# A retention layer with routed experts: heads scaled ahead of the shared product's addition, two biases added to residual rows by GpSimd

## What was changed

The heads' scaling (`normed`) moves ahead of `take_shared` in VectorE's program. The two bias additions leave TensorE: the matmuls with `bias_o` go, and GpSimd adds `bo` and `bs2`, now held as float32 on all partitions, to the residual rows in SBUF. It adds `bo` to row i at the start of slot i, and `bs2` to row t-1 there too; VectorE waits for each before its own addition to that row. The loading of the two biases changes to match.

```diff
-            bias_o = sa("bias_o", [P, 512], BF16)
+            bias_o = sa("bias_o", [P, 2, D])
...
+            for k, src in enumerate((bo, bs2)):
+                sp.dma_start(bias_o[:, k, :], src.partition_broadcast(P)).then_inc(q["bias_in"], 16)
...
-            sp.wait_ge(q["part_out"], 48)
-            sp.dma_start(bias_o[0:3, :].rearrange("k (a n) -> k a n", a=2), bias_parts[:, E:E + 2, :])\
-                .then_inc(q["bias_in"], 16)
...
                     for m in range(4):
                         for x in range(2):
-                            pe.matmul(bank[0][half(x), 0:D], gated[:, m, half(at(m, x))], wo[:, m, :],
-                                      start=(m == 0), stop=False)
-                    for x in range(2):
-                        mm = pe.matmul(bank[0][half(x), 0:D], ones_bf[:, half(x)], bias_o[:, 0:D], start=False, stop=True)
+                            mm = pe.matmul(bank[0][half(x), 0:D], gated[:, m, half(at(m, x))], wo[:, m, :],
+                                           start=(m == 0), stop=(m == 3))
                     mm.then_inc(q["wo_ready"], 1)
...
                 for k in range(2):
-                    pe.matmul(bank[2][:, 0:D], sh_hT[:, k, :], ws2_sb[:, k, :], start=(k == 0), stop=False)
-                mm = pe.matmul(bank[2][:, 0:D], ones_bf[:, :], bias_o[:, D:512], start=False, stop=True)
+                    mm = pe.matmul(bank[2][:, 0:D], sh_hT[:, k, :], ws2_sb[:, k, :], start=(k == 0), stop=(k == 1))
...
-            pe.wait_ge(q["bias_in"], 16)
...
-                if before:
-                    take_shared(t - 1, u - 2, route, route is not None and u == COUNTS_AT % B)
                 if tail:
                     dve.wait_ge(q["gn_pow_ready"], t + 1)
...
                                       .broadcast_to([P, 4, 4, VD]), ALU.mult).then_inc(q["normed_ready"], 1)
+                if before:
+                    take_shared(t - 1, u - 2, route, route is not None and u == COUNTS_AT % B)
...
                     dve.wait_ge(q["wo_ready"], t + 1)
+                    dve.wait_ge(q["bo_added"], t + 1)
                     dve.tensor_tensor(row(t), bank[0][:, 0:D], row(t), ALU.add).then_inc(q["wo_taken"], 1)
...
+                dve.wait_ge(q["bs2_added"], t + 1)
                 y = dve.tensor_tensor(row(t), bank[2][:, 0:D], row(t), ALU.add)
...
             def slot(i, u, scatters=(), head=True, tail=True):
                 t = i - 1
                 last = isinstance(i, int) and i == NCH - 1
+                if tail and some(t):
+                    add_bias(t - 1, 1, q["xn2_ready"], q["bs2_added"])
+                if head:
+                    add_bias(i, 0, q["xn_ready"], q["bo_added"])
                 for c, b in scatters:
                     scatter(c, b)
...
+            def add_bias(i, k, free, done):
+
+                pool.wait_ge(free, i + 1)
+                pool.tensor_tensor(stream[:, i, :], stream[:, i, :], bias_o[:, k, :], ALU.add).then_inc(done, 1)
...
+            pool.wait_ge(q["bias_in"], 32)
             slot(0, 0, tail=False)
...
+            add_bias(NCH - 1, 1, q["xn2_ready"], q["bs2_added"])
```

More of the change, by code:

```diff
@@ L112, in build @@
     y_rows = nc.dram_tensor("y_rows", [ROWS + 4 * E * P, D], F32, kind="Internal").ap()
-    bias_parts = nc.dram_tensor("bias_parts", [3, E + 2, D], BF16, kind="Internal").ap()
+    bias_parts = nc.dram_tensor("bias_parts", [3, E, D], BF16, kind="Internal").ap()
     with ExitStack() as ctx:
@@ L227, in build @@
         group_lt = cst[:, C_LT:C_LT + G * G].rearrange("p (g k) -> p g k", g=G)
-        names = """const_in rot_in x_in wqkv_in wg_in w_in b_in expert_in brow_in part_out bias_in be_in
+        names = """const_in rot_in x_in wqkv_in wg_in w_in b_in expert_in brow_in part_out bias_in be_in bo_added bs2_added
             setup_step parts_ready setup_dve setup_pool
@@ L253, in build @@
                        for a in range(2))
-        brows = squares[0:E + 2, :, :].rearrange("p a n -> p (a n)")[:, 0:D]
-        bres = normed[0:E + 2, 0:D]
-        bpart = gate_silu[0:E + 2, :, :, :].rearrange("p a m n -> p (a m n)").bitcast(BF16)[:, 0:3 * D]\
+        brows = squares[0:E, :, :].rearrange("p a n -> p (a n)")[:, 0:D]
+        bres = normed[0:E, 0:D]
+        bpart = gate_silu[0:E, :, :, :].rearrange("p a m n -> p (a m n)").bitcast(BF16)[:, 0:3 * D]\
             .rearrange("p (k n) -> p k n", k=3)
@@ L312, in _ @@
             sp.dma_start(stream[:, 0:B, :], by_pos[0]).then_inc(q["x_in"], 16)
-            for dst, src in ((brows[0:E, :], be2), (brows[E:E + 1, :], bo.rearrange("(a n) -> a n", a=1)),
-                             (brows[E + 1:E + 2, :], bs2.rearrange("(a n) -> a n", a=1))):
-                sp.dma_start(dst, src).then_inc(q["brow_in"], 16)
+            sp.dma_start(brows, be2).then_inc(q["brow_in"], 16)
+            for k, src in enumerate((bo, bs2)):
+                sp.dma_start(bias_o[:, k, :], src.partition_broadcast(P)).then_inc(q["bias_in"], 16)
             for dst, src in ((bs_col[:, 0:2], bs1), (bs_col[:, 2:4], bs3)):
@@ L867, in _ @@
         def _(dve):
-            dve.wait_ge(q["brow_in"], 48)
+            dve.wait_ge(q["brow_in"], 16)
             n = [0]
@@ L876, in then @@
                 dve.wait_ge(q["setup_step"], n[0])
-            dve.memset(bias_o[:, :], 0.0)
             then(dve.tensor_copy(bpart[:, 0, :], brows))
```

## The computation

```python
# attention (retention): 16 heads, key width 16, value width 32
q, k, v, g = x @ Wq + bq, (x @ Wk + bk) * scaling, x @ Wv + bv, x @ Wg + bg
qk  = einsum('bhsd,bhtd->bhst', rot(q), rot(k)) * mask       # decaying causal mask
out = einsum('bhst,bhtd->bhsd', qk / denom, v)
out = (out - mean) / sqrt(var + 1e-5)                        # per head
attention = (silu(g) * out) @ Wo + bo

# feed-forward: 16 experts, 2 picked for each token, and a shared part
y = sum over the two picked experts of weight * ((silu(x@We1+be1) * (x@We3+be3)) @ We2 + be2)
z = silu(x @ ws1 + bs1) * (x @ ws3 + bs3) @ ws2 + bs2
feed_forward = y + z

x = x + attention(layernorm(x))
x = x + feed_forward(layernorm(x))
```

## Where the time went without the edit

| | us |
|---|---|
| median of 3 runs | 1347.49 (1346.18 to 1348.75) |
| the profiled execution's own time | 1345.91 |
| its span | 1343.7 |
| TensorE busy | 1200.2 (89%) |
| VectorE busy | 944.3 (70%) |
| ScalarE busy | 578.3 (43%) |
| GpSimd busy | 578.6 (43%) |
| mean granted TensorE clock | 0.98 |

### Profiler output for the unedited kernel

One profiled execution on the slowest core, in us unless ns is written; L12 is line 12 of the kernel. 1 busy time (PEld: TensorE's weight loads), 2 busy tenths in 40 slices (PEclk: granted clock), 3 DMA queues, 4 the chain that ended last, 5 costly groups with the idle time before them and its releaser, 6 DMA issues.

```text
span 1343.7 us, 47494 instructions
## 1 busy us (share of the span) xinstructions
PE 1200.2 (89%) x17760; PEld 1020.9 (76%) x17760; DVE 944.3 (70%) x2818; ACT 578.3 (43%) x1764; POOL 578.6 (43%) x552
## 2 busy tenths in 40 slices
PE   1899999999999999999999999999978888999990
PEld 1688878787788778877887778777867777899880
DVE  4576677877877787787778787887855543447876
ACT  1333343334334333433433343334327677888760
POOL 0223323344445444543444344434434776555560
PEclk9899999999999999999999999999989999999995
DMA  8500013322223211111111112211144777759969
GB/s 211 194 14 14 26 10 73 85 68 73 65 66 96 65 42 58 53 49 42 57 53 50 57 58 68 74 49 46 54 122 132 206 203 205 187 175 299 342 225 316
DMA packets 157698, 143.78 MB, mean 107 GB/s; under 512 B 47955, under 2 KB 146334, under 8 KB 157470
## 3 DMA queue, kind: packets, MB, share of 16 engines
q1 hardware_dynamic: 143649, 102.92, 27.5%
q0 software_dynamic: 13824, 37.83, 7.6%
HBM read 77.59 MB, written 63.04 MB: 105 GB/s over the span
## 4 chain that ended last, share of the span: by engine, by line
PE 69%; DVE 12%; issue 7%; DMA 4%; SPq 4%; POOL 2%; ACT 1%; DVEq 0%; ACTq 0%; POOLq 0%
PE bank L500 13%; PE bank L596 9%; PE bank L559 9%; PE bank L589 8%; PE so_bank L650 5%; PE bank L606 5%; PE so_bank L704 4%; DVE normed L986 3%; DVE gated L1007 3%; PE bank L547 3%; PE bank L713 3%; PE bank L704 2%; DMA tile_x<-slot_rows 2%; PE so_bank L641 2%; PE bank L604 2%
## 5 line engine op out<-in xcount | busy, mean ns | idle before, releaser
L1319 POOL TENSOR_TENSOR rstd<-var_eps,half_neg 128x1 f32<-128x1 f32 x128 | 77.9, 609 | 514.2 <-DVE var_eps L891 514.2
L1341 POOL TENSOR_TENSOR gn_pow<-gn,half_neg 128x16 f32<-128x16 f32 x64 | 186.7, 2918 | 72.2 <-DVE gn L1038 72.2
L1378 POOL DMA_INDIRECT y_rows<-tile_y,tile_dest x160 | 157.1, 982 | 109.3 <-DVE tile_dest L1258 58.3
L778 ACT ACTIVATE squares<-so_bank 128x528 f32<-128x528 f32 x64 | 39.1, 612 | 271.4 <-PE so_bank L650 271.4
L596 PE MATMUL bank<-xnT,wg 128*128 128x128 f32 x1024 | 143.1, 283 | 0.0
L1350 POOL DMA_INDIRECT slot_rows<-stage,slot_i x128 | 127.5, 996 | 33.6 <-issue 31.4
L559 PE MATMUL bank<-wo,gated 128*64 128x256 f32 x1024 | 126.4, 388 | 16.6 <-DVE gated L1007 16.5
L589 PE MATMUL bank<-xn2T,ws 128*128 128x128 f32 x1024 | 131.3, 282 | 0.5 <-ACT xn2T L784 0.5
L596 PEld LDWEIGHTS bank<-xnT,wg 128*128 128x128 f32 x1024 | 125.5, 193 | 2.7
L500 PE MATMUL bank<-wqk,xnT_r 128*128 128x512 f32 x384 | 107.9, 414 | 17.4 <-DVE base L940 13.2
L589 PEld LDWEIGHTS bank<-xn2T,ws 128*128 128x128 f32 x1024 | 120.8, 194 | 1.1 <-ACT xn2T L784 1.1
(11 more groups left out here) (175 smaller groups left out, 2609.0 us busy)
## 6 DMA issues: line engine op xcount, KB each, us to landing
tile_x<-slot_rows SPq DMA_DIRECT2D x160, 128.5 KB
stage<-xn_rows SPq DMA_DIRECT2D x64, 256.0 KB
picked<-y_rows SPq DMA_DIRECT2D x32, 512.0 KB, 5.5
stream<-in_L_attn_x_dram SPq DMA_DIRECT2D x8, 1024.0 KB, 5.3
xn_rows<-xn SPq DMA_DIRECT2D x64, 128.0 KB, 1.7
out_dram<-stream SPq DMA_DIRECT2D x16, 512.0 KB
w<-in_L_ffn_We_dram SPq DMA_DIRECT2D x40, 128.0 KB, 3.0
tab<-table_rotary_dram SPq DMA_DIRECT2D x8, 512.0 KB, 4.5
```

The lines of the kernel that those rows point to most:

```text
L1319: pool.tensor_tensor(rstd[:, w:w + 1], var_eps[:, w:w + 1], half_neg[:, 0:1], ALU.pow).then_inc(ready, 1)
L1341: pool.tensor_tensor(gn_pow[:, :], gn[:, 2, :], half_neg[:, :], ALU.pow)\
L1378: pool.indirect_dma_start(out=y_rows, out_offset=bass.IndirectOffsetOnAxis(ap=tile_dest[:, t % 12:t % 12 + 1], axis=0), in_=tile_y[t % 4][ ...
```

## Forecast, written ahead of the run

It took TensorE's chain through some 63 slots of about 14.8 us as the bound. About 0.6 us a slot, less GpSimd's loss, left 0.45, or 28 us; some 1 us went to bias loads: 1319 us, range 1304 to 1334.

## On the chip

New time over old: 0.9764, so faster.

The changed kernel takes 1317.92 us (median of 4 runs, 1311.53 to 1319.13) against 1348.12 us before: a ratio of 0.9764, 95% interval 0.9737 to 0.9792, or 30.2 us faster. The profiled execution took 1311.53 us, the fastest of the changed kernel's runs, with a span of 1309.0 us.

The account below looks back on a forecast made before the run.

Parts of the forecast that it names:

- The sum without loss: TensorE's chain in each slot: 0.4 to 0.5 us from the order plus 0.2 from bias matmuls, 38 us over 63 slots.
- What the transposes wait for: TensorE's transposes of the scaled heads would wait only for the shared bank's emptying, about 0.45 us earlier than `normed` ended.
- The loss to GpSimd: GpSimd's additions overlap VectorE's rotation by about 1.4 us, costing up to 0.45 us a slot; a quarter to third of gain lost.
- strongest way to a slower kernel: GpSimd's additions stretch the rotation by over 1 us a slot; 0.2 us net loss gives 1360 us; chance of slower 0.06.
- The additions' size: Two 128x256 additions on GpSimd, estimated at 0.85 us each from its 128x132 addition of 0.45 us.
- the 1 us assumed: At the kernel's start, the two wider bias loads would cost some 1 us.
- the 28 us forecast: Gain over the slots after the assumed loss to GpSimd: 0.45 us a slot.

## Review

### Why the prediction was right in its result and wrong in two of its steps

**The main cause.** The change makes the kernel faster because it takes work and waiting off TensorE, which sets the pace of the 64 slots: 0.585 us a slot, 23.4 us over a stretch of 40 slots (600.3 to 576.9 us). The new order is the larger part. With the scaling of the heads moved ahead of the shared product's addition, and nothing else, the kernel took 1323.51 us, and its median slot, from the start of one slot's output product to the next, fell from 14.83 to 14.42 us. (Its stretch of 40 slots is only 13.4 us shorter, as one of these slots took 17.99 us: TensorE stood idle in it for 1.75 us and then ran at a lower granted clock.) With the biases on GpSimd and the old order it took 1336.13 us, with a median slot of 14.62 us. With both the median slot is 14.27 us. So the order saves 0.41 us, the biases 0.21 us, and both together 0.56 us.

**The sum without loss held.** The prediction put 0.4 to 0.5 us a slot on the order and 0.2 on the bias matmuls, 0.6 in all; measured in the median slot are 0.41, 0.21 and, together, 0.56 us.

**What the transposes wait for was named wrongly.** The prediction said that TensorE would next wait for the emptying of the shared product's bank. In the changed kernel the transposes of the heads start without a wait, and the scores behind them wait for ScalarE's split copies of the queries, 12.2 us in 54 slots. That is why the order gave 0.41 us and not the whole 0.49 us that TensorE used to wait for the heads. With the split copies made to end 0.28 us later and no work added, the kernel took 1334.37 us, 16.5 us more than the changed one, and its median slot was 0.28 us longer: the split is what sets the slot now. That the forecast of the order's share was near is partly luck, as another wait than the one named is what limits it.

**The loss to GpSimd did not occur.** The prediction took off about 0.15 us a slot, since GpSimd's additions would stretch the rotation beside them; its strongest way to a slower kernel rested on the same step. No such loss shows in the pace of the slots. With the additions cut from 256 columns to 2, which shortened each from 747 to 194 ns, the stretch of 40 slots took 576.9 us, the same as with full additions, and the rotation's products took 421 ns against 420. The step failed where it carried a slowdown over from one form of VectorE instruction to another. The slowdown that it started from is real: the second normalization takes 546 ns beside GpSimd's addition of the states, and 413 ns in all 64 slots once that addition is moved. But this subtraction has its source and its output in SBUF, while the rotation's products read one of their two inputs from PSUM. The Trainium skill (GPSIMD Engine Reference, section "8. Key points") says that GpSimd shares its SBUF interfaces with VectorE, and that contention arises with VectorE's instructions in a two-port mode or with two inputs in SBUF. By that rule the rotation's products, with one input in SBUF, are spared, and the trace agrees: 420 ns with and without the additions. It agrees for two inputs in SBUF too: the subtraction that makes the rounding remainder of the transposed x, which has both there, took 909 ns in place of 425 in the one slot in which a bias addition had begun just before it. Which mode the subtraction runs in, no run here shows.

**The additions' size** was put at 0.85 us; they take 0.747 us, in idle time of GpSimd.

**The start costs more than the 1 us assumed.** The first output product comes at 55.3 us instead of 52.7. With the two bias loads issued behind the weights, the first matmul came back from 27.54 to 25.92 us, so the loads ahead of the weights do hold those up; the first output product still came at 55.9 us, as the stores that VectorE waits for next then stood behind the loads.

**Why the total fits all the same.** 0.585 us a slot over 63 slots are 36.9 us, 8.9 us more than the 28 us forecast; the start took 1.6 us more than forecast. By the profiled executions, 1345.91 and 1311.53 us, the gain is 34.4 us, as slots and start have it. By the medians it is 30.2 us. The other 4 us lie in the spread of the runs: those of the changed kernel go from 1311.53 to 1319.13 us, and the profiled one is the fastest of them. Where such time can go is seen in the run with the bias loads behind the weights, whose slots are the same and which took 1319.45 us. Shortly before its last slot TensorE stood idle for 1.19 us, the granted clock from 965 to 970 us was 0.52, close to the lower of its two levels, and the last output product took 3.70 us, against 1.96 us in the profiled run of the changed kernel; from first to last output product it is 918.0 us against 911.5. That the changed kernel's other runs lost their time there is not shown. So the nearness of 1319 to 1317.92 us is in part luck: it owes something to a loss that was assumed in the wrong place. (28 us less the 1 us for the start would also have given 1320 us and not 1319.)

### What to carry to other kernels

Where an engine empties a shared bank and also prepares the next user's input, let it do first what is ready first: here a move of two instructions, with no work saved, was worth more than taking three matmuls out of every slot. Before counting a removed wait as gained, look for what ends next behind it: here TensorE next waited 0.23 us a slot for a second engine, ScalarE. When two kernels are compared over a stretch of slots, look for single disturbed ones: one slot of 17.99 us hid a fifth of what the order saves over 40 slots. When work is moved to GpSimd beside VectorE, look at where each VectorE instruction beside it reads and writes, and take the slowdown only from rows of the same form.

### What the runs showed of the hardware that was not expected

Whether GpSimd's additions stretch VectorE's work goes by the form of VectorE's instruction, and not by the overlap alone. Beside the 128x132 addition of 0.46 us, a one-source subtraction of 128x256 from SBUF to SBUF takes 546 ns instead of 413. Beside 1.44 us of GpSimd additions on 128x256, products with one input in PSUM and one in SBUF take the same time as without: 128x256 at 420 ns in the changed kernel, and 128x512 at 680 ns where the additions were later and covered the whole of it (with the state addition moved, 479.55 to 480.97 us over 480.25 to 480.93).

With both inputs in SBUF, the one that begins first keeps its time. Four times in the changed kernel a bias addition met the subtraction that makes the remainder of x (128x256, 425 ns alone). Three times VectorE had begun first: it kept its 424 to 425 ns, and GpSimd's addition took 0.94 to 1.00 us instead of 0.75. Once GpSimd had begun first, by 0.09 us: it kept its 0.72 us, and VectorE took 909 ns.
